# Third attention layer of an eight-block network: the skewed band loads, one transfer each or four, one per batch of 32 rows

**Profiler page.** One profiled execution on the slowest core, in us unless ns is written; L12 is line 12 of the kernel. 1 busy time (PEld: TensorE's weight loads), 2 busy tenths in 40 slices (PEclk: granted clock), 3 DMA queues, 4 the chain that ended last, 5 costly groups with the idle time before them and its releaser, 6 DMA issues. The chain is left out here.

```text
span 2267.8 us, 46290 instructions
## 1 busy us (share of the span) xinstructions
PE 1800.0 (79%) x16408; PEld 1306.8 (58%) x16408; DVE 1674.2 (74%) x3948; ACT 1071.9 (47%) x2023; POOL 838.7 (37%) x632
## 2 busy tenths in 40 slices
PE   6999965888888975499999567878887659997756
PEld 3777742555555643377777434555554448886544
DVE  5999996776666757789999846988999672224674
ACT  4888843455545422144444324555565323332532
POOL 3000017755555401134443343455444219911111
PEclk8999987999999997699999867988898769998877
DMA  3111102000000000100000174444444250000000
GB/s 117 54 53 45 59 14 77 18 18 18 18 18 17 18 1 5 25 12 13 24 23 12 20 240 130 145 150 145 156 150 142 65 213 20 19 0 7 1 1 21
DMA packets 130613, 129.41 MB, mean 57 GB/s; under 512 B 76565, under 2 KB 107131, under 8 KB 129682
## 3 DMA queue, kind: packets, MB, share of 16 engines
q1 hardware_dynamic: 129522, 126.78, 18.8%
q10 hardware_dynamic: 928, 0.47, 0.1%
HBM read 78.59 MB, written 40.81 MB: 53 GB/s over the span
## 5 line engine op out<-in xcount | busy, mean ns | idle before, releaser
L2825 ACT ACTIVATE l2a_pr<-l2a_ps_s,l2a_nm 128x512 f32<-128x512 f32 x256 | 174.1, 686 | 140.9 <-DVE l2a_nm L2748 138.3
L529 ACT ACTIVATE l0a_pr<-l0a_sm,l0a_nm 128x512 f32<-128x512 f32 x256 | 185.0, 723 | 47.7 <-DVE l0a_nm L398 46.4
L398 DVE CUSTOM_DVE_ANT_0 l0a_sm<-l0a_ps_s,l0a_tb 128x512 f32<-128x512 f32 x256 | 174.9, 684 | 25.1 <-PE l0a_ps_s L613 18.5
L1703 POOL TENSOR_TENSOR l1f_h<-l1f_lm,l1f_sg 128x512 f32<-128x512 f32 x72 | 92.5, 1284 | 184.8 <-DVE l1f_lm L1767 184.8
L2748 DVE TENSOR_REDUCE l2a_nm<-l2a_ps_s 128x2 f32<-128x1024 f32 x128 | 156.7, 1224 | 4.4
L2755 DVE STREAM_TRANSPOSE l2a_tt<-l2a_pr 128x1024 f32<-128x1024 f32 x128 | 158.0, 1234 | 0.9 <-ACT l2a_pr L2825 0.8
L621 PE MATMUL l0a_ps_p<-top_c_ident,l0a_pr 128*128 128x128 f32 x1024 | 155.7, 274 | 0.0
L621 PEld LDWEIGHTS l0a_ps_p<-top_c_ident,l0a_pr 128*128 128x128 f32 x1024 | 129.0, 141 | 22.0 <-issue 0.9
L1829 ACT ACTIVATE l1f_csb<-l1f_ps_c,l1f_b3e 128x512 f32<-128x512 f32 x128 | 88.1, 689 | 107.5 <-PE l1f_ps_c L1615 107.3
L2082 ACT ACTIVATE l2f_h<-l2f_ps_h 128x512 f32<-128x512 f32 x128 | 76.5, 599 | 131.6 <-PE l2f_ps_h L1615 125.4
L2049 DVE SCALAR_TENSOR_TENSOR l2f_acc<-l2f_ps_y,l2f_comb,l2f_acc 128x128 f32<-128x128 f32 x112 | 31.5, 345 | 134.6 <-PE l2f_ps_y L2123 134.6
(11 more groups left out here) (535 smaller groups left out, 5098.8 us busy)
## 6 DMA issues: line engine op xcount, KB each, us to landing
l_qband<-l2a_staged SPq DMA_DIRECT2D x16, 768.0 KB, 16.2
l2a_qb<-l_qband SPq DMA_DIRECT2D x16, 768.0 KB
l2a_sb<-l_pband SPq DMA_DIRECT2D x32, 384.0 KB
l0a_tb<-l_bias SPq DMA_DIRECT2D x16, 448.0 KB
l2a_ks<-l_k SPq DMA_DIRECT2D x16, 384.0 KB
l_pband<-l2a_pr SPq DMA_DIRECT2D x32, 192.0 KB, 8.1
l_pband<-l2a_pr SPq DMA_DIRECT2D x32, 144.0 KB, 2.4
l2f_upw<-in_L_ffn_up_weights SPq DMA_DIRECT2D x9, 512.0 KB, 11.2
```

The costliest lines, as they stand in the source:

```text
L398: v.tensor_tensor_reduce(sm[j % 4][:, :], ps_s[j % 2][:, :], tb[slot][:, off:off + N][:, ::-1], -1.0, 3e38, ALU.add, ALU.min, nm[:, j % 4: ...
L529: a.activation(pr[j % 4][:, :], sm[j % 4][:, :], ACT.Exp, bias=nm[:, j % 4:j % 4 + 1], scale=-1.0).then_inc(m["p_ready"], 1)
L2825: a.activation(pr[slot][:, 2 * (g % 2) + u, :], ps_s[g % 2][:, u, :], ACT.Exp, bias=nm[:, g % 2, u:u + 1], accum_out=rs[:, n % 2, 2 * (g % ...
```

**Old kernel.**

| | before |
|---|---|
| time, median of 3 runs | 2266.28 us (2262.83 to 2266.85) |
| profiled execution | 2269.38 us, span 2267.8 us |
| busy over the span | PE 79%, DVE 74%, ACT 47%, POOL 37% |
| the layer's loop | about 1372 to 1800 us of the span |
| in 1420 to 1780 us | PE 287.99 us, DVE 324.42, ACT 202.46, POOL 173.58 busy; granted clock 0.87; DMA share 0.47, 144 GB/s |

**Computes.**

```python
def _L2_attn_ref(x, w_qkv, w_proj, b_proj, rpe_q_table, rpe_k_table, rpe_v_table):
    ...
    idx = clip(arange(N)[None, :] - arange(N)[:, None], -31, 31) + 31      # N = 512
    attn = jnp.einsum('bhid,bhjd->bhij', q * scale, k)
    qL = jnp.einsum('bhid,hdm->bhim', q * scale, rpe_k_table)
    attn = attn + jnp.take_along_axis(qL, idx, axis=-1)
    kL = jnp.einsum('bhjd,hdm->bhjm', k * scale, rpe_q_table)
    attn = attn + jnp.swapaxes(jnp.take_along_axis(kL, idx, axis=-1), 2, 3)
    attn = jax.nn.softmax(attn, axis=-1)
    out = jnp.einsum('bhij,bhjd->bhid', attn, v)
    S = segment_sum(attn over keys, by idx)                                # 63 buckets
    out = out + jnp.einsum('inbh,hnd->bhid', S, rpe_v_table)
    return out.transpose(0, 2, 1, 3).reshape(B, N, C) @ w_proj.T + b_proj
```

**Patch.** Each skewed load (`q_load`, `s_load`) is issued as four transfers of 32 rows, one per batch, where it was one transfer of 4 x 32 rows. The bytes and the addresses are the same. Each of the four adds 16 to the semaphore, so that the waits on it count to four times as much.

```diff
--- before.py
+++ after.py
@@ -2584,31 +2584,32 @@
                         sp.wait_ge(m["o_ps"], 2 * h - 2)
                     sp.dma_start(rvt[h % 2][:, :, :].rearrange("p k n -> p (k n)"), rv_d[h]).then_inc(rv_slot_loaded[h % 2], 16)
 
-                def skewed(band, offset, step, width):
+                def skewed(band, b, offset, step, width):
 
                     pitch = width + GRP
-                    return bass.AP(band.tensor, band.offset + offset, [[GRP * pitch, B], [pitch + step, GRP], [1, width]])
+                    return bass.AP(band.tensor, band.offset + b * GRP * pitch + offset, [[pitch + step, GRP], [1, width]])
 
                 def q_store(h):
                     sp.wait_ge(m["l_ready"], ROUND["q", h, 3])
                     if h >= QBAND_RING:
                         before = h - QBAND_RING
-                        sp.wait_ge(qband_read[before % 2], 16 * (before // 2 + 1))
+                        sp.wait_ge(qband_read[before % 2], 16 * B * (before // 2 + 1))
                     sp.dma_start(qband[h % QBAND_RING][:, 0:ROW], staged[h % 2][:, :, :].rearrange("p a n -> p (a n)")).then_inc(q_stored[h % QBAND_RING], 16)
 
                 def q_load(h):
                     sp.wait_ge(q_stored[h % QBAND_RING], 16 * (h // QBAND_RING + 1))
                     if h >= 2:
                         sp.wait_ge(m["nm_ready"], PAIRS * (h - 1))
-                    src = skewed(qband[h % QBAND_RING], GRP - 1, -1, ROW)
-                    sp.dma_start(qb[h % 2][:, :, :].rearrange("p a n -> p (a n)"), src).then_inc(qband_read[h % 2], 16)
+                    for b in range(B):
+                        sp.dma_start(qb[h % 2][b * GRP:(b + 1) * GRP, :, :].rearrange("p a n -> p (a n)"),
+                                     skewed(qband[h % QBAND_RING], b, GRP - 1, -1, ROW)).then_inc(qband_read[h % 2], 16)
 
                 def p_store(o):
                     n, u = o // 2, 4 * (o % 2)
                     sp.wait_ge(m["p_ready"], 4 * o + 4)
                     if n >= PBAND_RING and o % 2 == 0:
                         before = n - PBAND_RING
-                        sp.wait_ge(s_read[before % 2], 16 * (before // 2 + 1))
+                        sp.wait_ge(s_read[before % 2], 16 * B * (before // 2 + 1))
                     dst = pband[n % PBAND_RING][:, GRP:].rearrange("p (a c) -> p a c", c=BAND)
                     src, sem = pr[o % PR_RING], p_stored[o % PR_RING]
                     if o % 4 == 0:
@@ -2625,7 +2626,9 @@
                         sp.wait_ge(p_stored[o % PR_RING], p_stores(o))
                     if n >= 2:
                         sp.wait_ge(m["st_ready"], n - 1)
-                    sp.dma_start(sb[n % 2][:, :, :].rearrange("p a n -> p (a n)"), skewed(pband[n % PBAND_RING], 1, 1, HROW)).then_inc(s_read[n % 2], 16)
+                    for b in range(B):
+                        sp.dma_start(sb[n % 2][b * GRP:(b + 1) * GRP, :, :].rearrange("p a n -> p (a n)"),
+                                     skewed(pband[n % PBAND_RING], b, 1, 1, HROW)).then_inc(s_read[n % 2], 16)
 
                 keys(0)
                 q_load(0)
@@ -2687,7 +2690,7 @@
 
                 def combine(h):
 
-                    g.wait_ge(qband_read[h % 2], 16 * (h // 2 + 1))
+                    g.wait_ge(qband_read[h % 2], 16 * B * (h // 2 + 1))
                     g.wait_ge(m["l_ready"], ROUND["k", h, KEY_ROUNDS - 1])
                     far = qb[h % 2][:, :, 2 * GRP:]
                     g.tensor_tensor(far, far, reached.unsqueeze(1).broadcast_to([P, NB, GRP]), ALU.mult).then_inc(m["added"], 1)
@@ -2696,7 +2699,7 @@
 
                 def cut(n):
 
-                    g.wait_ge(s_read[n % 2], 16 * (n // 2 + 1))
+                    g.wait_ge(s_read[n % 2], 16 * B * (n // 2 + 1))
                     g.tensor_tensor(sb[n % 2][:, :, 0:GRP], sb[n % 2][:, :, 0:GRP], inside.unsqueeze(1).broadcast_to([P, NB // 2, GRP]),
                                     ALU.mult).then_inc(m["masked"], 1)
 
```

**Effect.** Change in run time: -1.7%.

With the loads split by batch the kernel takes 2228.2 us (median of 4 runs, 2226.7 to 2229.57) where the kernel before takes 2266.57 us beside it (2262.83 to 2269.59): 38.4 us less, ratio 0.983, 95% interval 0.9814 to 0.9846. The profiled execution has a span of 2225.1 us; it is the fastest of its four (2226.7 us), and the profiled one of the kernel before (2269.38 us) is slower than that kernel's median, so the two profiles differ by 42.7 us and the medians by 38.4 us.

The account below looks back on a forecast made before the run. VectorE was taken to set the pace in the third attention layer; 31 us of its waits plus 4 us at the loop's ends, less 2 us of new waits, made 33 us off 2266.3: 2233 us, range 2221 to 2252.

Parts of the forecast that it names:

- about 2.2 us of waits a head: Third attention layer's loop: VectorE waits 30.1 us in 360 us for `l2a_sb` and scores, about 2.2 us a head.
- I expected 31 us here: VectorE's waits in the loop: about 26 of 30.1 us go, scaled by 16/13.5 heads to 31 us.
- both of its waits: VectorE's waits for `l2a_sb` (18.4 us) and scores (11.7 us) were both traced back to DMA.
- The price of nine more issues a head: SyncE: nine added issues at 0.57 us, at most 5 us a head, roughly paid by 6 us of vanished back-pressure.
- filling and draining the loop, 4 us: At the loop's start and end, where the same loads are waited for: perhaps 4 us more gained.
- The 2 us held back for new waits: New waits of TensorE or queueing were to give 2 us of the gain back.
- The total of 33 us: Whole kernel: 33 us less of 2266.3 us.
- That 768 KB would need some 2 us: Query-band load: spread over all engines, 768 KB would need some 2 us and not 8.
- The rate of 421 GB/s: DMA rate read in the microsecond of the plain store, against 98 GB/s with a skewed load in flight.
- The strongest way to the other side: Few engines per 32-row transfer: extra issues delay key loads, half reaches VectorE, about 2300 us; chance of slower 0.05.

**Why the prediction was right.**

The main cause: each skewed load had an outermost dimension of 4 and therefore ran on four of the sixteen DMA engines, at 98 GB/s; split by batch it has one of 32 and runs on all of them (most often 13 or 14 packets of an exponentials' load in flight at once, where it was 4). One transfer whose outermost dimension was made 128, with no split at all, took 2225.1 us and one of 4 in another row order 2265.7 us, beside 2228.2 us with the split and 2266.6 us before. With 2 it took 2458.3 us.

The Trainium skill, "DMA: Bandwidth & Descriptors", section "Why a DMA increments its semaphore by 16 and not by 1", states the rule: a DMA uses the largest number of engines up to 16 that divides the slowest dimension of both sides. Here the SBUF side has 128 or 32 partitions and the DRAM side 2, 4, 32 or 128; the traces agree, with a DMA share of 0.12 at 2, 0.24 to 0.28 at 4 and 0.93 to 1.00 in three stretches with load and store together at 32 and 128.

Why that cost 38 us, as an estimate. By the packet records a 6 KB row took 0.238 us of an engine and a 3 KB row 0.121 us (medians), so the loads of a head were 128 x 0.238 + 256 x 0.121 = 61 us of engine time: 15.4 us on each of four engines. The other traffic, by the queue's share of 45.9% of the engines between 1420 and 1780 us and a head of 26.6 us, was (0.459 x 16 x 26.6 - 61) / 16 = 8.4 us on every engine. So those four were busy for some 23.8 of each 26.6 us (25.7 with the means, 0.268 and 0.147 us), and what passed through them (the stores of both bands, the keys) queued: the store of the query bands took 16.2 us to land and takes 6.1 us now, although it was not changed. The store of the exponentials' bands took 8.1 us and takes 3.1 us; SyncE, which had to see it landed before it could issue the exponentials' load, waited 75.6 of 320 us for that, and no longer waits for it.

The busy share is not the whole account. Either kind of load, split alone, takes the same 5.7 us a head off each of the four engines (30.5 us of rows over sixteen and not over four, an estimate), yet the query loads were worth 35.3 us and the exponentials' loads 14.5 us. The query load is one piece of 768 KB right in front of the query bands' store, and GpSimd waits for it before it cuts. With only the query loads split that store landed after 5.8 us. With only the exponentials' loads split it landed after 15.9 us, and VectorE still waited 12.1 of 320 us for the cut band. The granted clock is not the cause: over the 320 us it rose from 0.89 to 0.94 with the split, but only to 0.91 with one transfer of outermost dimension 128, at the same time. Point by point:

- That VectorE set the pace and had about 2.2 us of waits a head to lose was right. The 16 heads, from the first score addition to the last, took 419.1 us and take 388.7 us. I expected 31 us here; it was 30.4 us between the two profiles, and 30.7 us with one transfer whose outermost dimension is 128 (388.4 us). VectorE is busy 98% of the stretch that it was busy 90% of.
- That both of its waits (for the band that GpSimd cuts, for the scores of a new head) led back to those loads was right: neither is left, but for 2.9 us of 320. With only the query loads split the kernel took 2231.6 us, with only the exponentials' loads split 2252.4 us; 35.3 and 14.5 us are together more than 38, since the first alone brings VectorE to 312.77 busy us of 320 and leaves the second almost nothing.
- The price of nine more issues a head was put at 5 us of SyncE at most, and as paid for by the 6.01 us that one key load was held. All issues of the layer's skewed loads took 27.2 us of SyncE before and take 95.3 us now, 4.3 us a head more, and that key load takes 0.42 us. Both were right. With three issues a head and no split the time was the same within the intervals.
- The term that was mis-sized is filling and draining the loop, 4 us. The first query load was issued at 1347.9 us and VectorE's first score addition came 24.0 us later; now (1349.3 and 1367.3 us) it is 18.0 us. From the last score addition to the last transpose of the cut band it was 13.8 us and is 9.4 us. That is 6.0 + 4.4 = 10.4 us. The first part hangs on the query load: with only that kind split, and with one transfer of outermost dimension 128, it is 18.0 us too, with only the exponentials' loads split it stays 24.4 us.
- The 2 us held back for new waits did not come. 30.4 + 10.4 = 40.8 us in the profiled executions, where the sum had 33 us; the profiles differ by 42.7 us and the medians of all runs by 38.4 us. The total of 33 us fell short mainly by the ends of the loop.
- That 768 KB would need some 2 us was too little as a time to land: one transfer on all engines took 5.7 us from issue to landing, with the store behind it on the same engines. It did not matter, as no engine waits for it any more. The rate of 421 GB/s was read as that of the plain store alone; by the packet records an exponentials' load was in flight in the same microsecond and held 0.26 of the engines.

The strongest way to the other side was put as: if a 32-row transfer still goes through few engines, the extra issues delay the key loads and the kernel takes about 2300 us. It was tried by giving each of the four an outermost dimension of 4, and the forecast was wrong: the time was 2250.3 us. The issues took 131.3 us of SyncE instead of 27.2, 6.5 us a head more, and TensorE's wait for the keys fell from 34.0 to 27.2 us instead of growing. Splitting a transfer that stays on four engines gains 17 us by itself. The order in which the rows are read is not the reason (one transfer with another order: 2265.7 us); the order in which they are written was not tried. The packet records of the exponentials' loads have four packets in flight during 74% of a load's time instead of 59%, but they have the same 74% where only the query loads were split and these loads were one transfer, so splitting a load is not what makes it less ragged. The cause of the 17 us stays open.

**What to carry to other kernels.**

Read the DMA share while one big transfer is in flight: a flat 0.25 or 0.12 at full row lengths says that the access pattern keeps it on 4 or 2 of 16 engines, and the outermost dimension of the DRAM side is where to look. Make that dimension long, by splitting off the short outer one (32 here) or by laying the data out at one stride (128 here); both gave the same time, within the intervals. Price the cure by the engine that the delayed data feeds (here VectorE's 2.2 us a head plus the ends of the loop), and look at unchanged transfers as well, since they queue in the same engines: here one landed 10 us sooner. Of several such loads, mend the largest single piece first; here it alone gave 35.3 of the 38.4 us.

**What the runs showed of the hardware that was not expected.**

Four transfers of 192 KB on four engines each were faster than one of 768 KB on four engines (2250.3 and 2265.7 us), though a 3,072-byte packet took 121 ns in both (medians). And with the loads on all sixteen engines a packet takes longer on the mean: 174 ns in place of 147 ns for 3,072 bytes at nearly the same median (126 and 121 ns), and 328 in place of 268 ns for the 6,144 bytes of the query bands' stores and loads. With that the DMA share over the loop rose from 0.48 to 0.62 while 150 GB/s became 158: part of a higher share is slower packets and not more bytes.
